# Second attention layer of a Flamingo block on one core: TensorE adds the masks of the row maxima in even slots, VectorE in odd slots

## The diff under test

In slots with an even number, the PE writes the masks into the two MX banks by two matmuls of the identity with the masks (384 columns each), and the matmuls of the maxima add to them. VectorE then takes the maxima with two plain reductions over both heads: one over the blocks of the first 128 queries (2 x 128 columns), one over those of the others (2 x 256 columns). In odd slots all is as before.

```diff
                         need_latest(pe, ("max", i + 1, s - 1) if s else ("max", i, 7))
+                        if causal_band and s % 2 == 0:
+                            for b_ in range(2):
+                                mm(MX[:, b_, 0:SPAN], ident16[:, :], masks[:, :], start=True, stop=False)
...
+                    on_pe = causal_band and s % 2 == 0
+
                     def maximum(t):
...
                             last = mm(MX[:, b_, c0:c0 + k1_], Q1[r, w_, g, t * P:(t + 1) * P], K1[r, w_, g, 0:k1_],
-                                      start=True, stop=True, tile_position=(j * SLOT, 0))
+                                      start=not on_pe, stop=t == TT - 1 or not on_pe, tile_position=(j * SLOT, 0))
...
-                        for b_ in range(2):
+                        if s % 2 == 0:
+                            blocks = MX[:, :, 0:SPAN].rearrange("p h (b k) -> p h b k", k=P)
+                            V.tensor_reduce(bmax[:, 0, h0:h0 + 2], blocks[:, :, 0, :], AX.X, ALU.max, negate=True)
+                            last = V.tensor_reduce(bmax[:, 1, h0:h0 + 2], MX[:, :, P:SPAN], AX.X, ALU.max, negate=True)
+                        for b_ in range(2 if s % 2 else 0):
                             for t, cols in enumerate((slice(0, P), slice(P, SPAN))):
                                 last = V.tensor_tensor_reduce(masked[:, b_, cols], MX[:, b_, cols], masks[:, cols], -1.0, 3.0e38,
                                                               ALU.add, ALU.min, bmax[:, t, h0 + b_:h0 + b_ + 1])
```

## The computation

```python
q = apply_rope(proj(query, Wq, bq)) * Dh ** (-0.5)
k = apply_rope(proj(key, Wk, bk))
v = proj(value, Wv, bv)
scores = jnp.einsum('bhqd,bhkd->bhqk', q, k)
rel = kv_idx - q_idx
mask = (rel > 0) | (rel < -WINDOW)          # WINDOW = 128
scores = jnp.where(mask[None, None], neg, scores)
probs = jax.nn.softmax(scores, axis=-1)
out = jnp.einsum('bhqk,bhkd->bhqd', probs, v)
return out.transpose(0, 2, 1, 3).reshape(Bq, Sq, D) @ Wo.T + bo
```

## Where the time went without the edit

| | |
|---|---|
| time, median of 3 (lowest to highest) | 1815.4 us (1813.87 to 1815.58) |
| profiled execution: time, span | 1814.29 us, 1812.4 us |
| whole span: PE, DVE, ACT, POOL busy | 88%, 69%, 55%, 42% |
| 1060 to 1390 us, in the second attention layer: PE busy | 283.45 of 330 us |
| the same stretch: DVE busy | 290.98 of 330 us |
| the same stretch: ACT, POOL busy | 192.55, 144.39 us |
| the same stretch: granted PE clock | 0.96 |
| fused mask and maximum (L1359), first and last start | 1030.0, 1393.4 us |
| L1359, 128 and 256 columns, 512 in all | 150.6 us busy, mean 350 ns |

### Its profile

How to read it: one execution, slowest core, us unless ns; L and a number is a source line. 1 busy time by engine, 2 the same in 40 slices (tenths; PEclk the granted TensorE clock), 3 DMA queues, 4 the chain that set the end, 5 groups by cost and what they waited for, 6 DMA issues and landing times. The chain is left out here.

```text
span 1812.4 us, 44921 instructions
## 1 busy us (share of the span) xinstructions
PE 1592.9 (88%) x16664; PEld 1234.6 (68%) x16664; DVE 1247.6 (69%) x3643; ACT 995.1 (55%) x1728; POOL 762.7 (42%) x932
## 2 busy tenths in 40 slices
PE   4689999875999999999999578889887689999995
PEld 3355666544888888888888345566554379898863
DVE  4688888744646555555556689988988266857766
ACT  4377878644445544444443245666654358677741
POOL 2155657785510010010004733443455144677754
PEclk9699999986999999999999689999999799999998
DMA  8764334214384465355322443432334456899944
GB/s 294 202 140 70 69 65 76 57 47 112 126 232 164 135 201 187 115 195 185 104 68 88 117 95 84 83 74 58 65 74 119 164 169 213 273 291 298 307 130 127
DMA packets 297706, 257.02 MB, mean 142 GB/s; under 512 B 198047, under 2 KB 270155, under 8 KB 296216
## 3 DMA queue, kind: packets, MB, share of 16 engines
q1 hardware_dynamic: 271256, 168.84, 34.6%
q0 software_dynamic: 26240, 85.32, 14.4%
HBM read 102.98 MB, written 107.74 MB: 116 GB/s over the span
## 5 line engine op out<-in xcount | busy, mean ns | idle before, releaser
L1649 PE MATMUL ps<-m_xT,m_w_halves 128*128 128x256 f16 x3360 | 414.1, 273 | 0.7 <-issue 0.7
L1649 PEld LDWEIGHTS ps<-m_xT,m_w_halves 128*128 128x128 f16 x3360 | 329.7, 98 | 39.9 <-issue 1.0
L1161 ACT ACTIVATE a_probs<-ps 128x1024 f32<-128x1024 f32 (+1 forms) x256 | 234.6, 916 | 165.1 <-PE ps L994 160.0
L1668 PE MATMUL ps<-m_w_halves,m_hiddenT 128*128 128x256 f16 x1680 | 229.2, 273 | 3.5 <-DVE m_hiddenT L1764 3.5
L1277 POOL TENSOR_TENSOR a_probs<-a_probs,a_half_above 128x512 f32<-128x512 f32 x128 | 162.1, 1269 | 153.6 <-ACT a_probs L1161 153.1
L1725 ACT ACTIVATE m_hiddenT<-m_hidden 128x256 f16<-128x256 f32 x280 | 116.6, 416 | 197.3 <-DVE m_hidden L1761 197.3
L1764 DVE TENSOR_TENSOR m_hiddenT<-m_hidden,m_hiddenT 128x256 f16<-128x256 f32 x280 | 119.2, 426 | 135.0 <-ACT m_hiddenT L1725 134.0
L1616 POOL DMA_DIRECT2D expert_out<-m_y x40 | 28.9, 722 | 431.7 <-DVE m_y L1744 429.2
L994 PE MATMUL ps<-a_Q,a_K 32*128 32x256 f16 (+1 forms) x2048 | 147.5, 263 | 67.1 <-DVE a_neg_max L1359 32.9
L1362 DVE TENSOR_REDUCE a_qT<-ps 128x4 f16<-128x1024 f32 x128 | 156.7, 1224 | 50.1 <-PE ps L1005 49.0
L994 PEld LDWEIGHTS ps<-a_Q,a_K 32*128 32x128 f16 x2048 | 82.5, 94 | 150.0 <-issue 61.6
(11 more groups left out here) (320 smaller groups left out, 3027.3 us busy)
## 6 DMA issues: line engine op xcount, KB each, us to landing
routed<-m_zeros POOLq DMA_DIRECT2D x32, 768.0 KB
r_space<-routed SPq DMA_DIRECT2D x48, 512.0 KB, 5.1
routed_out<-m_y SPq DMA_DIRECT2D x48, 512.0 KB
r_w_load<-in_L_w SPq DMA_DIRECT2D x24, 896.0 KB, 7.7
dispatched<-r_xT SPq DMA_DIRECT2D x10, 1024.0 KB, 6.5
expert_out<-m_y POOLq DMA_DIRECT2D x40, 256.0 KB, 2.6
a_ctx_in<-in_ctx SPq DMA_DIRECT2D x32, 256.0 KB, 2.9
m_experts_load<-in_L_experts SPq DMA_DIRECT2D x18, 384.0 KB, 3.5
```

The lines of the kernel that those rows point to most:

```text
L1161: A(pr[:, g % 2, 2 * jp:2 * jp + 2, :], SC[:, :, 0:SPAN], ACT.Exp, scale=1.0 / math.sqrt(DH)).then_inc(asem["ex"], 1)
L1649: last = mm(psum[:, v % HB, m * CH:(m + 1) * CH], wh[:, u, ws_, m, d_ * F0 + f_ * P:d_ * F0 + (f_ + 1) * P], xT[:, q % XB, xs_ * KT + d_, ...
L1668: last = mm(psum[:, 4 + 2 * (q % 2) + t, 0:D], hT[:, hs_, f_, t * P:(t + 1) * P], wh[:, u, ws_, 2, f_ * D:(f_ + 1) * D], start=f_ == 0 and ...
```

## A guess before measuring

Neither engine alone sets the pace: most slots are bound by DVE, a good part by PE. PE's addition of 13 us less DVE's saving of about 8 us makes some 5 us slower: 1820 us, range 1807 to 1831.

## Measured

New time over old: 1.0023, so close to no change.

| | before | with the change |
|---|---|---|
| median | 1816.49 us (28 runs, 1810.09 to 1821.29) | 1821.02 us (28 runs, 1812.64 to 1825.02) |
| ratio | | 1.0023, 95% interval 1.0014 to 1.0031 |
| profiled span | 1812.4 us | 1813.0 us |
| first to last exponential of the second attention layer | 1052.0 to 1407.5: 355.5 us | 1046.2 to 1408.1: 361.9 us |

The kernel became 4.5 us slower. The profiled spans hide it: that execution of the changed kernel reached the second attention layer 6 us earlier (1046.2 against 1052.0 us), in stages which the change does not touch. So the stage is measured from its first exponential to its last, and that stretch grew by 6.4 us.

The account below looks back on a forecast made before the run.

Parts of the forecast that it names:

- the place of PE's new matmuls: Even slots: mask matmuls stand behind the wait for DVE's maxima, so they lengthen the hand-over from DVE to PE to DVE.
- DVE's saving a slot: DVE's maxima in even slots: 0.95 us after against 1.11 us, 0.16 us less, in 64 slots at most 10 us.
- about 8 us: DVE's saving in even slots, showing where PE's addition does not and in some more.
- PE's addition a slot: Two mask matmuls in each even slot occupy PE 0.42 us, up to 27 us in 64 slots.
- The share of slots: Even slots: PE's addition shows in about half (13 us), DVE's saving in the others and some more (about 8 us).
- Half of the even slots: PE's addition shows in about half of the 64 even slots: 32 x 0.42 = 13 us.
- The even slots as those in which PE has the least idle time: In even slots PE has the projections of q, k and v, so its idle time is least there; no size given.
- The strongest way to the other side: DVE bounds nearly every even slot, PE's addition falls into its 54 us of waiting, the whole 10 us shows: 1805 us.
- The delay of scores and exponential: Even slots: PE's mask matmuls also delay the scores and their exponential; no size given.

Follow-up runs that it names:

- DVE's part alone: Against the kernel before: in even slots DVE takes two plain reductions instead of four fused instructions, PE adds no masks; 1808.48 us, ratio 0.9951.
- Each part alone: Against the kernel before: PE's masks into MX with DVE's fused instructions kept, 1823.72 us; or DVE's two reductions without PE's masks, 1808.48 us.

## Afterwards

### Why the prediction came out right, and which of its steps did not

The prediction was 1820 us, some 5 us slower; measured were 1821.02 us against 1816.49, ratio 1.0023 (1.0014 to 1.0031).

**The main cause** is the place of PE's new matmuls, as the prediction held. The bank of the maxima has one buffer, so PE may write the masks only once DVE has finished the maxima of the slot before, and DVE can go on with its maxima only once PE has written masks and scores. With DVE's shorter maxima and two equal extra matmuls ahead of that wait, the kernel took 1811.5 us (ratio 0.9983, 0.9969 to 0.9996); with them behind it, 1820.8 us (1.0027, 1.0011 to 1.0042), although those matmuls were overwritten and served nothing. That is 8 to 9 us for the place, against 3 to 6 us for the mere occupancy of PE. A somewhat lower granted clock (0.948 against 0.950) may hold a part of the 8 to 9 us, by estimate 4.7 us at most.

How the place becomes time is shown in part. In one slot seen in both traces DVE stands idle 0.43 us longer (0.39 to 0.82 us) and wins back 0.17 us by the shorter maxima. But this is the case of a minority: in 43 of the 64 slots PE reaches the new matmuls without having waited, and only 19 of DVE's 64 new pairs of reductions started after a wait. Between the two profiled executions, masks ahead and masks behind, most slots take the same time; 3.4 of the 10.4 us lie in one slot, in which DVE waits for a gather by DMA, up to 2.0 us in one trace and 3.4 us in the other. The change has the same long wait (3.2 us, against 1.7 us before). The prediction did not have it, and why that gather takes 4.8 us from its issue to DVE's start, instead of 3.2 us, stays open.

**DVE's saving a slot: right.** The prediction derived 0.95 us for the two reductions from the cost of other rows, against 1.11 us; they occupy 0.94 us. DVE's part alone, with the masks of those maxima left out, took 1808.5 us, 6.5 us less than before by the medians and 8.9 us by the ratio (0.9951, 0.9934 to 0.9969), where the prediction had put "about 8 us"; the clock, granted at 0.949 against 0.944, may have a part in it.

**PE's addition a slot: right behind a wait, a little high elsewhere.** It was taken as 0.42 us from the pair of matmuls that writes the masks of the scores. The new pair takes 0.42 us without a wait ahead of it and 0.43 us with one, in both cases up to the matmuls of 32 rows that follow. A pair which another pair of mask matmuls follows takes only 0.33 us (1289.73 to 1290.06), and this is what happens to the pair of the scores' masks where PE doesn't wait: there both pairs take 0.74 us instead of 0.42 us for one, an addition of 0.32 us. The Trainium skill, "TensorE: Matmul & The Clock Gate", section "Wait — 56ns, not 53.3ns?", gives the distance of warm matmuls as the columns over 2.4 GHz plus 2.5 ns: for two of 384 columns an estimate of 0.325 us. The trace agrees where mask matmuls follow each other; the 0.1 us more ahead of the matmuls of 32 rows are not in that rule.

**The share of slots: a guess, and in part luck.** "Half of the even slots", 13 us, was the term for PE's part, and 8 us the term for DVE's. Each part alone gave +8.7 us (ratio 1.0040, 1.0020 to 1.0060) and -6.5 us (0.9951), which add up to +2.2 us by the medians and -1.6 us by the ratios; together they gave +4.5 us. So on top of DVE's shorter maxima PE's part costs about 11 us (13 us by the ratios), which is what the term of 13 us stands for, and on top of PE's masks DVE's saving is worth about 4 us by the medians, 3 us by the ratios, not clear of noise. The sum of +13 and -8 us came close because the one term was sized, without a reason given, as if the other part were there.

**The even slots as those in which PE has the least idle time: not borne out.** With the same change in odd slots the kernel took 1819.0 us (ratio 1.0018, 1.0003 to 1.0032), and the stage 362.7 against 361.9 us. The two intervals would still hide a gain of some 4 us. That DVE's other work between two maxima decides instead is seen in single slots and not tested.

**The strongest way to the other side** was that PE's addition would fall into its 54 us of waiting for DVE and DVE's whole saving would show. A part of it happened: in a stretch of 330 us of the stage PE's waits fell by 15.8 us (54.4 to 38.6). But DVE's waits for PE rose by 13.8 us (22.5 to 36.3), as much as its busy time fell over the whole span, and the stage became longer both in its first eight sequences (175.6 to 179.6 us) and in the next seven (165.8 to 168.3 us). PE's waits for DVE did not mean that PE had time to spare: the new work could only begin when that wait was over.

**The delay of scores and exponential**, which the prediction also named, can be seen: in the same stretch ScalarE's exponentials wait 104.9 us for the scores instead of 96.5 us. What it costs is not separated from the rest by any run here.

### What to carry to other kernels

Where two engines hand one buffer back and forth, ask of added work whether it can begin before the hand-over. A wait is room only for work that doesn't need what the wait is for: the same two matmuls cost 3 to 6 us in 1810 ahead of the wait and 12 to 14 us behind it. And when work moves from one engine to the other, time the two halves apart, and both together: the busier engine's saving (0.17 us a slot) and the other's new cost (0.32 to 0.43 us) fall on the same loop, so that the total of busy time says little. Look also for single long waits: a few slots can hold most of a difference.

### What the runs showed of the hardware

A kernel whose matmuls of the maxima add to masks already in the bank takes no measurable time more than one whose matmuls overwrite them: 1820.76 and 1820.80 us. Two matmuls of 384 columns occupy PE for 0.33 us when matmuls of the same kind follow, and for 0.42 us when matmuls of 32 rows follow, with no wait between. Two reductions of 256 and 512 columns occupy DVE for 0.34 and 0.60 us (the first in some slots only 0.28 us), four fused mask-and-maximum instructions over the same 768 columns, with their reads of the accumulator, for 1.11 us. After PE had stood idle for 3.48 us in the eighth sequence, its clock was granted at 1.2 GHz, and the new pair took 0.75 us (1207.96 to 1208.71) instead of 0.43 us.
